# First convolution: x in two scaled fp16 halves in place of three bf16 parts

**Profile.** How to read it: one execution, slowest core, us unless ns; L and a number is a source line. 1 busy time by engine, 2 the same in 40 slices (tenths; PEclk the granted TensorE clock), 3 DMA queues, 4 the chain that set the end, 5 groups by cost and what they waited for, 6 DMA issues and landing times. The chain is left out here.

```text
span 2914.7 us, 40171 instructions
## 1 busy us (share of the span) xinstructions
PE 2267.4 (78%) x9767; PEld 1203.3 (41%) x9768; DVE 1841.5 (63%) x4274; ACT 1234.4 (42%) x1957; POOL 830.4 (28%) x770
## 2 busy tenths in 40 slices
PE   2476669998999997388899999988593666666666
PEld 1233234554555554255566666655362121121113
DVE  6699801112212223388866666678547999999997
ACT  0199970221222212244344444433254555555555
POOL 0140000000111212387777777778400000000000
PEclk9768879999999999699999999999796788888897
DMA  1500000000000000233333333333200000000000
GB/s 67 185 1 1 1 14 10 1 1 4 1 5 1 5 15 22 53 78 79 75 82 83 83 81 86 84 73 77 40 1 5 0 1 8 1 8 8 0 8 17
DMA packets 156487, 99.19 MB, mean 34 GB/s; under 512 B 130420, under 2 KB 141484, under 8 KB 156094
## 3 DMA queue, kind: packets, MB, share of 16 engines
q0 software_dynamic: 22784, 70.58, 8.7%
q1 hardware_dynamic: 133566, 26.98, 4.6%
HBM read 90.21 MB, written 20.03 MB: 38 GB/s over the span
## 5 line engine op out<-in xcount | busy, mean ns | idle before, releaser
L847 PE MATMUL cv_py<-counts,part 125*128 125x500 fp8e4 (+1 forms) x3150 | 605.7, 355 | 12.8 <-DVE counts L1048 12.1
L1719 PE MATMUL at_pn<-at_w,heads 125*65 125x500 f32 (+1 forms) x700 | 392.3, 668 | 212.3 <-DVE at_w L1919 211.4
L1207 POOL DMA_INDIRECT gm_hs<-table,gm_slot x416 | 438.6, 1054 | 182.7 <-issue 99.0
L1247 PE MATMUL gm_pg<-gm_W,gm_hid 128*128 128x256 f32 x1664 | 472.9, 407 | 0.2 <-DVE gm_hid L1311 0.2
L847 PEld LDWEIGHTS cv_py<-counts,part 125*128 125x128 f16 (+1 forms) x3150 | 291.2, 99 | 323.6 <-DVE part L1085 12.5
L1797 ACT ACTIVATE at_e<-at_leaky,at_el_low 125x500 f32<-125x500 f32 (+1 forms) x350 | 227.7, 665 | 234.3 <-DVE at_leaky L1909 232.1
L1247 PEld LDWEIGHTS gm_pg<-gm_W,gm_hid 128*128 128x128 f32 x1664 | 283.3, 190 | 95.0 <-issue 35.3
L653 PE MATMUL cs_acc<-cs_oh_k,cs_oh_s 128*125 128x500 bf16 x547 | 194.9, 494 | 112.5 <-ACT cs_acc L700 69.8
L1719 PEld LDWEIGHTS at_pn<-at_w,heads 125*65 125x65 f32 x700 | 85.2, 158 | 476.7 <-DVE at_w L1919 457.6
L1337 DVE SCALAR_TENSOR_TENSOR aggr<-gm_pa,aggr 125x256 f32 x416 | 175.5, 422 | 118.7 <-DVE aggr L1337 107.9
L1909 DVE SCALAR_TENSOR_TENSOR at_leaky<-at_rows,at_el_rest 125x500 f32<-125x500 f32 (+1 forms) x350 | 235.8, 675 | 6.7 <-ACT at_rows L1789 6.1
(11 more groups left out here) (279 smaller groups left out, 2838.1 us busy)
## 6 DMA issues: line engine op xcount, KB each, us to landing
gm_attr<-attr_s SPq DMA_DIRECT2D x416, 32.0 KB
attr_s<-in_edge_attr POOLq DMA_DIRECT2D x1, 12500.0 KB
gm_edge<-pairs SPq DMA_DIRECT2D x416, 1.0 KB
gm_hs<-table,gm_slot POOLq DMA_INDIRECT x416
X<-in_x SPq DMA_DIRECT2D x1, 3125.0 KB
table<-X SPq DMA_DIRECT2D x6, 500.0 KB
out<-at_y POOLq DMA_DIRECT2D x6, 500.0 KB, 8.2
pairs<-row SPq DMA_DIRECT2D x1, 781.2 KB
```

The lines of the kernel that those rows point to most:

```text
L847: m = nc.tensor.matmul(py[:, g % 2, h, 0:k * P], part[:, i, h * 128:(h + 1) * 128], C[:, i, s0 * P:(s0 + k) * P], start=first and n == 0, ...
L1207: p.indirect_dma_start(out=hs[:, q, j, :], out_offset=None, in_=dram["table"], in_offset=bass.IndirectOffsetOnAxis(ap=slot[:, q, j:j + 1], ...
L1247: nc.tensor.matmul(pg[:, j, :], hid[:, q, j % 2, i, j // 2 * ET:(j // 2 + 1) * ET], W2[:, i, :], start=i == 0, stop=False)
L1719: nc.tensor.matmul(pn[:, n % 2, 0:k * P], H[:, i, n % 2, :], w[:, u % EB, 0:k * P], start=first, stop=last).then_inc(used, 1)
```

**Starting point.**

| quantity | value |
|---|---|
| time, median of 3 runs | 2903.76 us (2900.15 to 2917.34) |
| profiled execution, its own time | 2916.75 us |
| its span | 2914.7 us |
| mean granted TensorE clock | 0.897 |
| TensorE busy | 2267.4 us (78%) |
| VectorE busy | 1841.5 us (63%) |
| ScalarE busy | 1234.4 us (42%) |
| GpSimd busy | 830.4 us (28%) |

**Computes.**

```python
src, tgt = (edge_index[0], edge_index[1])
xt = jnp.einsum('ni,oi->no', x, W) + b
out = jax.ops.segment_sum(xt[src], tgt, num_segments=num_nodes)
deg = jax.ops.segment_sum(jnp.ones_like(tgt, dtype=x.dtype), tgt, num_segments=num_nodes)
out = out / (deg + 1.0)[:, None]
...
x = _layernorm(x + _L0_gnn_ref(x, L0_gnn_W, L0_gnn_b, edge_index), axis=-1)
```

**Modification.** x is loaded in the index stage from ScalarE's queue, in five pieces; ScalarE writes their absolute values in bf16, and 75 matmuls of TensorE sum them, over the nodes, once as a row and once as a column. VectorE makes of these a bound for each feature (`x_row` its reciprocal, `x_col` the bound). After the last slot VectorE scales x and splits it into two fp16 halves with three operations over all of x. The first convolution uses these two halves, and ScalarE multiplies the bound back when it evicts. The load, the three parts and GpSimd's subtractions leave the slot stage. The diff, cut to its core:

```diff
@@ index_tables
+        XB = 5
+        X, absx = tab["X"], sb("absx", [P, NB, D], BF16)
+        ones16, x_bound = sb("ones16", [P, P], BF16), sb("x_bound", [P, D], F32)
...
+            @block.scalar
+            def _(a):
+                for k in range(NB // XB):
+                    a.dma_start(X[:, k * XB:(k + 1) * XB, :],
+                                dram["x"][k * XB * P:(k + 1) * XB * P, :].rearrange("(b p) f -> p b f", p=P)).then_inc(x_in[k], 16)
+                for k in range(NB // XB):
+                    a.wait_ge(x_in[k], 16)
+                    a.activation(absx[:, k * XB:(k + 1) * XB, :], X[:, k * XB:(k + 1) * XB, :], ACT.Abs).then_inc(x_abs, 1)
...
                 v.wait_ge(table_done, 1)
+                v.wait_ge(x_summed, 1)
+                v.tensor_scalar(x_bound[:], ps_row[:], 1.02 / 32768, 1e-30, ALU.mult, ALU.max).then_inc(chain, 1)
+                v.tensor_scalar(tab["x_col"][:], ps_xcol[:], 1.02 / 32768, 1e-30, ALU.mult, ALU.max)
+                v.wait_ge(chain, 10)
+                v.reciprocal(tab["x_row"][:], x_bound[:])
...
                 nc.tensor.matmul(ps_e[:], delta[:], past[:], start=True, stop=True).then_inc(tile_sums, 1)
+                t.wait_ge(const, 12)
+                for b in range(NB):
+                    t.wait_ge(x_abs, b // XB + 1)
+                    nc.tensor.matmul(ps_row[:], ones16[:], absx[:, b, :], start=b == 0, stop=b == NB - 1)
+                for h in range(2):
+                    for b in range(NB):
+                        last = nc.tensor.matmul(ps_xcol[:, h:h + 1], absx[:, b, h * 128:(h + 1) * 128], ones16[:, 0:1],
+                                                start=b == 0, stop=b == NB - 1)
+                last.then_inc(x_summed, 1)
@@ count_slots
-            @block.sync
-            def _(sp):
-                sp.dma_start(X[:], dram["x"].rearrange("(b p) f -> p b f", p=P)).then_inc(x_in, 16)
...
-                    g.tensor_tensor(rest[:, n, b % 2, :], rest[:, 0, b % 2, :] if n else X[:, b, :], parts[n][:, b, :],
-                                    ALU.subtract).then_inc(restd[n], 1)
...
                     v.tensor_scalar(oh_k[:, r, :], iota[:], tab["slot_key"][:, t:t + 1], None, ALU.is_equal).then_inc(onehot, 1)
+                v.tensor_tensor(scaled[:], X[:], tab["x_row"][:].rearrange("p (a f) -> p a f", a=1).broadcast_to((P, NB, D)),
+                                ALU.mult).then_inc(split, 1)
+                v.wait_ge(split, 1)
+                v.tensor_copy(halves[0], scaled[:]).then_inc(split, 1)
+                v.wait_ge(split, 2)
+                v.tensor_tensor(halves[1], scaled[:], halves[0], ALU.subtract)
...
-                def part_of(b, n):
-                    if n:
-                        a.wait_ge(restd[n - 1], b + 1)
-                    a.copy(parts[n][:, b, :], rest[:, n - 1, b % 2, :] if n else X[:, b, :]).then_inc(part[n], 1)
...
-                    if w == 0:
-                        a.wait_ge(x_in, 16)
-                    for n in range(3):
-                        if 0 <= w - n < NB:
-                            part_of(w - n, n)
@@ conv_layers
-        sources = [(three, odd), (odd, even), (even, odd), (odd, even)]
+        sources = [(even, odd), (odd, even), (even, odd), (odd, even)]
...
+                            if L == 0:
+                                scale = tab["x_col"][:, h:h + 1]
+                            else:
+                                scale = 1.0 / 128 if L == 1 else tab["unscale"][:, L - 2, h:h + 1]
```

More of the change, by code:

```diff
@@ L78, in index_tables @@
             "next_zeroed", "next_in", "backs", "back_sum", "row_steps")]
-        with nc.Block() as block:
+        XB = 5
+        X, absx = tab["X"], sb("absx", [P, NB, D], BF16)
+        ones16, x_bound = sb("ones16", [P, P], BF16), sb("x_bound", [P, D], F32)
+        ps_row = c.enter_context(nc.psum_tensor("ps_row", [P, D], F32))
+        ps_xcol = c.enter_context(nc.psum_tensor("ps_xcol", [128, 2], F32))
+        x_in = [sem(f"ix_x{k}") for k in range(NB // XB)]
+        x_abs, x_summed = sem("ix_x_abs"), sem("ix_x_sum")
+        with nc.Block() as block:
+            @block.scalar
[6 more added lines that the diff above has]
+                    a.activation(absx[:, k * XB:(k + 1) * XB, :], X[:, k * XB:(k + 1) * XB, :], ACT.Abs).then_inc(x_abs, 1)
             @block.sync
@@ L115, in _ @@
                        allow_small_or_imprecise_dtypes=True).then_inc(const, 1)
+                g.memset(ones16[:], 1.0).then_inc(const, 1)
             @block.vector
@@ L566, in count_slots @@
         X, counts = tab["X"], tab["counts"]
-        parts = [t[:].bitcast(BF16).rearrange("p (b f) -> p b f", f=D) for t in tab["parts"][0:3]]
+        halves = [t[:].rearrange("p (b f) -> p b f", f=D) for t in tab["parts"]]
         iota = sb("iota", [ET, W * NB], I16)
@@ L571, in count_slots @@
         oh_k = sb("oh_k", [ET, RING, W * NB], BF16)
-        rest = sb("rest", [P, 2, 2, D])
+        scaled = sb("scaled", [P, NB, D])
         zeros = sb("zeros", [P, W * NB])
@@ L582, in count_slots @@
         acc = c.enter_context(nc.psum_tensor("cs_acc", [P, BANKS, BANK], F32))
-        const, onehot, pe_done, evicted, zeroed, x_in, attr_copied, overd, over_summed = map(sem, (
-            "const", "onehot", "pe", "evicted", "zeroed", "x_in", "attr_copied", "over", "over_sum"))
-        part, restd = [sem(f"part{n}") for n in range(3)], [sem(f"rest{n}") for n in range(2)]
+        const, onehot, pe_done, evicted, zeroed, attr_copied, overd, over_summed, split = map(sem, (
+            "const", "onehot", "pe", "evicted", "zeroed", "attr_copied", "over", "over_sum", "split"))
         deg_summed, deg_out, deg_turned, window_seen = map(sem, ("deg_summed", "deg_out", "deg_turned", "window_seen"))
@@ L604, in _ @@
                                 dram["edge_attr_64"].rearrange("(a e) f -> a (e f)", a=400)).then_inc(attr_copied, 16)
-                def rest_of(b, n):
-                    g.wait_ge(part[n], b + 1)
-                    if n:
[L609 to L613, removed]
-                    g.tensor_tensor(rest[:, n, b % 2, :], rest[:, 0, b % 2, :] if n else X[:, b, :], parts[n][:, b, :],
-                                    ALU.subtract).then_inc(restd[n], 1)
[L616 to L619, removed]
                 with g.If(unsorted == 0):
@@ L712, in conv_layers @@
         Q = tab["parts"]
-        three = [t[:].bitcast(BF16).rearrange("p (b f) -> p b f", f=D) for t in Q[0:3]]
-        even, odd = ([t[:].rearrange("p (b f) -> p b f", f=D) for t in pair] for pair in (Q[0:2], Q[3:5]))
-        sources = [(three, odd), (odd, even), (even, odd), (odd, even)]
+        even, odd = ([t[:].rearrange("p (b f) -> p b f", f=D) for t in pair] for pair in (Q[0:2], Q[2:4]))
+        sources = [(even, odd), (odd, even), (even, odd), (odd, even)]
         C, X = tab["counts"], tab["X"]
@@ L783, in layer @@
         def layer(L):
-            digits = digits16[:] if L else digits16[:].bitcast(BF16)
-            return signals[L], signals[L - 1] if L else None, *sources[L], digits, L == 3
+            return signals[L], signals[L - 1] if L else None, *sources[L], digits16[:], L == 3
         def if_dense(eng):
@@ L972, in take @@
                                 a.wait_ge(S["projected"], g - 1)
-                            scale = {0: 1.0, 1: 1.0 / 128}.get(L)
-                            if scale is None:
-                                scale = tab["unscale"][:, L - 2, h:h + 1]
+                            if L == 0:
+                                scale = tab["x_col"][:, h:h + 1]
+                            else:
+                                scale = 1.0 / 128 if L == 1 else tab["unscale"][:, L - 2, h:h + 1]
                             a.activation(yt[:, g % 2, h, 0:k * P], py[:, g % 2, h, 0:k * P], ACT.Copy,
@@ L2113, in phase @@
             own.release()
-        phase(index_tables, dram, tab)
-        phase(sort_edges, dram, tab)
+        tab["X"], tab["x_col"] = sb("X", [P, NB, D]), sb("x_col", [128, 2])
         tab["counts"] = sb("counts8", [P, NB, NPAD], F8)
-        tab["X"] = sb("X", [P, NB, D])
         with ExitStack() as c:
-            tab["parts"] = [c.enter_context(nc.sbuf_tensor(f"part{i}", [P, NB * D], F16)) for i in range(3)]
+            tab["x_row"] = c.enter_context(nc.sbuf_tensor("x_row", [P, D], F32))
+            phase(index_tables, dram, tab)
+            phase(sort_edges, dram, tab)
+            tab["parts"] = [c.enter_context(nc.sbuf_tensor(f"part{i}", [P, NB * D], F16)) for i in range(2)]
             with ExitStack() as slots:
@@ L2128, in graph_network @@
             phase(count_beyond, dram, tab)
-            tab["parts"] += [c.enter_context(nc.sbuf_tensor(f"part{i}", [P, NB * D], F16)) for i in (3, 4)]
+            tab["parts"] += [c.enter_context(nc.sbuf_tensor(f"part{i}", [P, NB * D], F16)) for i in (2, 3)]
             rows = {n: c.enter_context(nc.sbuf_tensor("row_" + n, [P, 3, D], F32))
```

**Predicted.** It took VectorE's slot making, stopped by the wait for x, and TensorE in the first convolution as the bounds. The sum was 2904 - 45 - 67 + 14 = 2806 us, between 2780 and 2838 us.

**Outcome.** The kernel now needs 3.3% less time.

The changed kernel takes 2808.22 us (median of 4 runs, 2805.68 to 2824.51) against 2910.55 us for the kernel before (4 runs, with one added in the same comparison to the three above): ratio 0.9671, 95% interval 0.9636 to 0.9706. The profiled execution took 2808.45 us, its span is 2806.7 us, and the mean granted TensorE clock is 0.908.

The account below looks back on a forecast made before the run.

Parts of the forecast that it names:

- First convolution: TensorE-bound first convolution: two halves for three parts drop 300 long and 50 short matmuls, saving 67 us.
- the forecast's strongest way to slower: First convolution: TensorE's clock stays low, long matmuls take 0.42 us, kernel takes 2971 us; chance of slower 0.02.
- Slot stage: Building the one-hots: without the wait for x and GpSimd's subtractions, it ends about 45 us earlier.
- the later windows keep their pace: Slot stage after its early part: pace unchanged, set by ScalarE's evictions.
- Index stage: Index stage: 75 added matmuls cost 12 us, at most 17, and VectorE's three operations 2 us.
- should be in by then: Index stage: x has landed before its sums start, as the large edge-attribute copy hasn't started; no time added.
- Split of x on VectorE: After the slots: at most 39 us, beside degree sums and ScalarE's looks; adds nothing, at worst 5 us.

**Why the prediction was right, and the step of it that failed.**

The kernel went from 2910.55 to 2808.22 us. The main cause is two stages: the first convolution lost its third operand, and with it a third of its matmuls and 64.2 us, and the stage that builds the edge counts ("slot stage") lost the wait for x and GpSimd's subtractions, 46.4 us; the index stage gave back 15.7 us.

- **First convolution: forecast -67 us, measured -64.2 us.** TensorE was busy all the time at full clock, 474 matmuls in 100 us, so every dropped matmul counts in full: 350 of them, 300 with 500 columns at 0.21 us. With the lower half multiplied a second time in the changed kernel, again 1050 matmuls, the convolution took 234.4 us, against 233.9 us before and 169.7 us after the change. TensorE's busy time fell by 65.7 us, close to the 67; but the last projections now wait 2.5 us for ScalarE's eviction, which the forecast didn't have. That the granted clock might stay low through the first convolution, the forecast's strongest way to slower, didn't come: it was 1.00 between 440 and 540 us.
- **Slot stage: forecast -45 us, measured -46.4 us.** The forecast took the time the kernel before needed for the slots up to 193 us (127 us for 192) less the time at VectorE's free pace (81 us). The runs divide it. With x loaded early but still cast into three parts, the stage was 24.6 us shorter than before; with a late load awaited again in the changed kernel, and no casts, it was 28.4 us longer than after. So about 25 to 28 us were the wait, and 18 to 22 us GpSimd's subtractions, beside which a one-hot of 0.24 us took 0.69 us; VectorE's busy time from the first one-hot to the last fell from 255.5 to 233.3 us, and its waits for TensorE from 43.3 to 19.0 us. That the later windows keep their pace held: 355 slots in 172.2 us before, 354 in 171.5 us after. The wait of ScalarE was 50.45 us long, but only the part after the eight PSUM banks were full, 24.9 us on VectorE, cost anything.
- **Index stage: forecast +14 us, measured +15.7 us, and the step failed; that the sizes are close is luck.** It said that x "should be in by then", because the large copy of the edge attributes hasn't started, and gave 12 us to the 75 matmuls. In the trace x's last piece comes at 45.6 us, 7.6 us after the tables' chain ends; behind it there are 1.3 us for ScalarE's absolute values, 2.7 us for the matmuls left, and 2.3 us for VectorE. `src` and `dst` come 2.2 us later beside x; that is 16.1 us in all, and 15.7 us of it arrive at the first one-hot. The load ran at some 120 GB/s with 0.3 of the DMA engines' time, with no large copy beside it, and the kernel before shows the same rate once its copy has ended. In three kernels with this index stage x's last piece came at 43.9, 45.6 and 48.0 us, and the next stage began 10.4 us behind it each time. With each piece split into 112 and 13 partitions the rate rose to between 189 and 311 GB/s up to 16.5 us, x was in at 29.0 us, and the stage was 4.3 us shorter. There all 75 matmuls took 6.4 us, half of the 12 us forecast: a matmul with one column costs 0.03 us (50 in 1.39 us), not nearly the 0.23 us of one with 276 columns, which had served as the bound. So matmuls priced too high stood in for a late x priced at nothing.
- **Split of x on VectorE: at most 39 us and hidden, measured 17.1 us and hidden.** The bound came from a subtraction of 512 elements in 1.05 us whose inputs are spaced apart; over 6400 neighbouring elements one takes 6.8 us, half as much per element. The stage's tail is 54.9 us long in both kernels, and ScalarE's look for counts above the cap (45.4 us) fills most of it, beside which the split stays hidden.

The sum of these terms was -98 us and the trace has -94.9 us; the three misses, 1.4 us the one way and 2.8 and 1.7 us the other, partly cancel. The measured medians are 102 us apart, and the two profiled spans 108 us: a stage that the change doesn't touch, the gated messages, took 1004.5 us in the one trace and 991.6 us in the other. Over six traces of six kernels that are alike in this stage it takes either some 990 or some 1006 us, so a median over four runs can move by several us with it alone. That the forecast of 2806 us met 2808.22 us so closely owes something to this: the runs of each kernel lie in a lower and an upper group some 16 us apart, its base of 2904 us was the median of three runs with two in the lower group, and three of the four runs after the change are in the lower one too. Group by group the change is worth 94 to 95 us; from the later median of 2910.55 us the same sum gives 2813 us.

**What to carry to other kernels.**

An engine that waits early in a pipelined stage costs only what its buffers can't hold; the price is the idle time of the engine that bounds the stage (24.9 us here), not the length of the wait (50.45 us). Work moved into an earlier stage is priced by when its data land there, so read the rate of that very transfer from the trace: this one ran at 0.3 of the DMA engines' time wherever it stood. And helper work on GpSimd can slow VectorE without a wait in the trace; compare the shortest and the longest duration of one instruction.

**What the runs showed of the hardware that was not expected.**

**A transfer of 125 partitions leaves most DMA engines idle.** All loads of x over 125 partitions ran near 0.3 of the 16 engines' time and some 120 GB/s, in the kernel before too after its large copy had ended; split into 112 + 13 partitions it gave 0.9 up to 16.5 us, and then 0.3 again up to 27 us. The Trainium skill, DMA: Bandwidth & Descriptors, section on why a DMA increments its semaphore by 16, says that a transfer of this kind is shared out over the largest number of engines up to 16 that divides the outermost sizes of both its sides; that makes 5 for 125 and 16 for 112. The share of 0.3 agrees with 5/16 = 0.31, and the 0.9 with 16 engines; why the last stretch of the split load fell back to 0.3 stays open.

**The gated messages take one of two times.** From the first matmul of that stage to the attention's first mask it took 1004.5 us in the profiled execution of the kernel before, 1006.1 us in that with only the load moved, and 1007.9 us in both the changed kernel with a late load awaited and the one with x loaded in 112 + 13 partitions; but 991.6 us in the changed kernel and 988.4 us in the one that multiplies the lower half twice. None of these kernels differs in that stage. In the longer ones VectorE's one-hots there take longer in the mean, though their median is 0.34 us in all six, so only some of them do. The mean of 416 is 0.61 us in the kernel before and 0.51 us in the changed one.

The single runs lie in two groups as well, some 15 to 20 us apart, and each profiled execution lies in the group that its gated messages would put it in; for the runs without a trace this is argued and not shown. The ten runs of the kernel before with only the load moved lie at 2877 to 2883 us (five) and at 2896 to 2905 us (five). The granted clocks of the two groups overlap (0.903 to 0.907 and 0.903 to 0.906), so the clock doesn't tell them apart. What decides between the two wasn't tried.

**A reciprocal is slow.** Over 256 elements it took 1.75 us, beside 0.42 us for a multiplication and maximum over as many, read from PSUM.
